# State-space block with LoRA feed-forward on eight cores: ScalarE's decay exponentials and output split in other slots, opening refilled with gate tiles and a LoRA factor, last group reordered

**Profiler page.** How to read it: one execution, slowest core, us unless ns; L and a number is a source line. 1 busy time by engine, 2 the same in 40 slices (tenths; PEclk the granted TensorE clock), 3 DMA queues, 4 the chain that set the end, 5 groups by cost and what they waited for, 6 DMA issues and landing times.

```text
span 485.6 us, 7694 instructions; the slowest of 8 cores (478.2 to 485.6 us)
## 1 busy us (share of the span) xinstructions
PE 452.4 (93%) x2705; PEld 373.9 (77%) x2705; DVE 346.0 (71%) x540; ACT 276.8 (57%) x448; POOL 274.7 (57%) x239
## 2 busy tenths in 40 slices
PE   7894899899989998999999998999999998999994
PEld 3683776678878887888878887888878887888761
DVE  2497778588667876786767767687678766786654
ACT  4555556754865458555855566644845586543610
POOL 5446865466456663468275745567356736665531
PEclk9797989999999999999999999999999999999998
DMA  7764980195236833495228823584348623572000
GB/s 206 237 209 99 279 302 25 47 267 186 89 126 201 196 129 113 149 241 194 86 88 235 238 91 109 163 250 131 88 144 240 213 86 100 133 221 80 2 22 22
DMA packets 39093, 73.27 MB, mean 151 GB/s; under 512 B 4144, under 2 KB 12736, under 8 KB 38672
## 3 DMA queue, kind: packets, MB, share of 16 engines
q1 hardware_dynamic: 38640, 72.18, 49.9%
q10 hardware_dynamic: 288, 0.52, 0.4%
q0 software_dynamic: 128, 0.09, 0.2%
HBM read 72.38 MB, written 0.39 MB: 150 GB/s over the span
## 4 chain that ended last, share of the span: by engine, by line
PE 56%; ACT 16%; DVE 16%; issue 5%; DMA 4%; SPq 1%; POOL 1%; POOLq 0%; ACTq 0%; DVEq 0%
PE bank L375 11%; PE bank L377 11%; PE bank L376 11%; DVE conv L846 10%; PE bank L445 8%; PE bank L459 5%; ACT conv L673 4%; PE bank L432 4%; DMA wgt<-w_gate 3%; ACT conv L686 2%; ACT dec L708 2%; ACT woh L659 2%; PE bank L472 2%; ACT ygh L722 1%; DVE gy L981 1%
## 5 line engine op out<-in xcount | busy, mean ns | idle before, releaser
L846 DVE SCALAR_TENSOR_TENSOR conv<-bank,ctab,conv 128x511 f32<-128x511 f32 (+3 forms) x240 | 169.9, 708 | 103.6 <-ACT conv L673 97.9
L1111 POOL TENSOR_TENSOR wcl<-rawc,wch 128x512 fp32r<-128x512 f32 x77 | 99.8, 1297 | 60.8 <-ACT wch L653 60.8
L375 PE MATMUL bank<-hTh,wch 128*128 128x512 f32 x292 | 123.9, 424 | 8.0 <-DVE conv L846 6.3
L377 PE MATMUL bank<-hTh,wcl 128*128 128x512 f32 x292 | 117.2, 402 | 0.0
L376 PE MATMUL bank<-hTl,wch 128*128 128x512 f32 x292 | 117.2, 401 | 0.0
L1125 POOL TENSOR_SCALAR dT<-conv,ctab 128x128 f32<-128x128 f32 x64 | 49.0, 765 | 98.9 <-ACT conv L686 98.4
L686 ACT ACTIVATE conv<-conv 128x512 f32<-128x512 f32 x64 | 40.5, 632 | 93.7 <-DVE conv L846 93.6
L673 ACT ACTIVATE conv<-bank,ctab 128x512 f32<-128x512 f32 x80 | 59.3, 741 | 52.4 <-PE bank L377 52.0
L1117 POOL TENSOR_TENSOR wol<-rawo,woh 128x1024 fp32r<-128x1024 f32 x30 | 71.5, 2384 | 24.2 <-ACT woh L659 24.2
L375 PEld LDWEIGHTS bank<-hTh,wch 128*128 128x128 f32 x292 | 56.6, 194 | 21.7 <-DVE conv L846 7.0
L445 PE MATMUL bank<-hTo,wgt 128*128 128x128 f32 x512 | 69.6, 281 | 2.5 <-DMA wgt<-w_gate 2.4
(11 more groups left out here) (126 smaller groups left out, 522.9 us busy)
## 6 DMA issues: line engine op xcount, KB each, us to landing
rawc<-w_tiles SPq DMA_DIRECT2D x73, 256.0 KB, 4.0
wgt<-w_gate SPq DMA_DIRECT2D x64, 256.0 KB, 3.3
rawo<-w_out SPq DMA_DIRECT2D x30, 512.0 KB, 4.3
dec<-cs_scr SPq DMA_DIRECT2D x16, 512.0 KB, 6.2
ecsb<-ecs_scr SPq DMA_DIRECT2D x16, 256.0 KB, 5.7
wcc<-w_c SPq DMA_DIRECT2D x8, 256.0 KB, 6.2
lab<-lora_a SPq DMA_DIRECT2D x1, 1024.0 KB, 6.1
lab<-lora_b SPq DMA_DIRECT2D x1, 1024.0 KB, 8.2
```

The costliest lines, as they stand in the source:

```text
L375: nc.tensor.matmul(out_, wh, xh, start=first, stop=False)
L377: return nc.tensor.matmul(out_, wl, xh, start=False, stop=last)
L846: V.scalar_tensor_tensor(out=o, in0=i, scalar=tab(g, w + TAPS - 1 - s), in1=o, op0=ALU.mult, op1=ALU.add).then_inc(done, 1)
L1111: G.tensor_tensor(wcl[:, i % NW].rearrange("p k n -> p (k n)"), rawc[:, i % NRAW, :], wch[:, i % NW].rearrange("p k n -> p (k n)").bitcast ...
```

**Timings so far.**

- times of three runs, us: 485.9, 497.59, 498.98 (median 497.59)
- profiled execution: its own time, us: 487.57
- span of its slowest core (core 1), us: 485.6
- spans of the 8 cores, us: 478.2 to 485.6
- mean granted TensorE clock by core: 0.978 to 0.988
- busy: TensorE (PE): 452.4 us, 93%
- busy: VectorE (DVE): 346.0 us, 71%
- busy: ScalarE (ACT): 276.8 us, 57%
- busy: GpSimd (POOL): 274.7 us, 57%
- chain that ended last, by engine: PE 56%, ACT 16%, DVE 16%, issue 5%, DMA 4%

**Reference program.**

```python
# attention layer (Mamba-2 style), x: (2, 512, 512); 8 groups of 16 heads of 64 channels, chunks of 128 tokens
h = x * rsqrt(mean(x * x) + EPS) * norm_w
gate, hBC, dt = split(h @ in_proj_w.T)            # 8192, 8192 + 1024 + 1024, 128 columns
hBC = silu(causal_conv(hBC, conv_w, conv_b))      # 4 taps
hid, B, C = split(hBC);  dt = softplus(dt + dt_bias);  A = -exp(A_log)
# per chunk: Y_diag = (C B^T * exp(segsum(A dt))) (hid dt); Y_off = C states exp(cumsum(A dt))
y = (Y_diag + Y_off + Dp * hid) * silu(gate)
y = y * rsqrt(mean over the group's 1024 channels(y * y) + EPS) * gnorm_w
x1 = layernorm(x + (x + y @ out_proj_w.T))
# feed-forward: W = kernel + A_eff^T B_eff^T + lora_A_shared^T lora_B_shared^T; A_eff, B_eff = gate-weighted sums of 16 factors
out = layernorm(x1 + x1 @ W + bias)
```

**Modification.**

- Opening: the loads of gate tiles 4 to 7 and of tiles 7 and 8 are issued among the LoRA loads; TensorE forms gate tiles 4 to 7 and the first LoRA factor between the projections of tiles 4 and 5, which in turn moves behind the first two hidden transposes. The first LoRA factor is now summed by four accumulated matmuls with a selector that GpSimd scales by the gate (four small products), instead of one matmul after four GpSimd passes over the factor. `weff` is loaded two slots later. `difference` for group 0 takes head by head with a minimum against 0, and the Abs passes of group 0 are gone; VectorE's first product with the cross term moves from slot 6 to slot 7, the second from slot 8 to slot 9.
- Inner groups: the Abs passes for the next group are in slots 6 and 7 instead of 7 and 8, the Exp passes in slot 7 instead of 8; `split_out` of the fourth pair is in slot 8 instead of 9.
- Last group: `split_out(LAST * NPAIR)` a slot sooner, the two following tile splits behind the last `conv_last`, the column sums in two halves around the last output products, and VectorE's `take_sum(LAST - 1)` behind `apply_gate`.

```diff
@@ -193,7 +193,8 @@
         pa, pcs, pdec, pdtd, pecs = (hflat[:, i:j] for i, j in zip(cuts[:-1], cuts[1:]))
         ones = cbm[:, :]
         colsum = lab[:, 0, 0:D]
-        lsel = zz[:, 0:P]
+        lsel = zz[:, :].rearrange("p (k n) -> p k n", k=KD)
+        lone = sq[:, D:D + P]
         ra, rb = rab[:, 0:D], rab[:, D:]
         la, lb = (lab[:, i].rearrange("p (k o) -> p k o", k=KD) for i in range(2))
@@ -324,13 +325,16 @@
             load_gate(3)
             load_tile(5)
             load_tile(6)
+            load_gate(4)
+            load_gate(5)
+            load_tile(7)
             sp.dma_start(la, lora_a).then_inc(s_la, 16)
-            load_tile(7)
+            load_gate(6)
+            load_gate(7)
+            load_tile(8)
             sp.dma_start(lb, lora_b).then_inc(s_lb, 16)
             sp.dma_start(ra[RANK:2 * RANK, :], lora_as).then_inc(s_lsh, 16)
             sp.dma_start(rb[RANK:2 * RANK, :], lora_bs).then_inc(s_lsh, 16)
-            for k in range(CT // 2, CT - 1):
-                load_gate(k)
             sp.wait_ge(s_cs, NC)
             sp.dma_start(cs_scr, pcs[:, OWN:]).then_inc(s_scr, 16)
@@ -341,14 +345,14 @@
             for g in range(NG):
                 for t in range(NT):
                     n = g * NT + t
-                    if 2 < n < NTILES + CT // 2 - 5:
+                    if 3 < n < NTILES + CT // 2 - 5:
                         load_tile(n + 5)
                     if n == 3:
                         sp.wait_ge(s_scr2, 16)
                         load_growth(0)
-                    if n == 4:
+                    if n == 6:
                         sp.dma_start(weff[:, :, :], ffn_w).then_inc(s_kern, 16)
-                    if t > 1 and n > 4:
+                    if t > 1 and n > 5:
                         load_gate(g * CT + t - 2 + GATE_LEAD)
                     if t == (6 if g == 0 else 3) and g < LAST:
                         load_decay(g + 1, 0)
@@ -514,22 +518,30 @@
                     ins = nc.tensor.matmul(where, part, onec[:, :], start=(i == 0), stop=(i == len(parts) - 1))
                 ins.then_inc(nrm, 1)
 
-            def sum_columns():
-
-                pe.wait_ge(s_weffs, KD)
-                pe.wait_ge(s_onec, 1)
-                pe.wait_ge(hev, NHID)
-                for k in range(KD):
-                    ins = nc.tensor.matmul(bank[2][:, :], onesm[:, :], weff[:, k, :],
-                                           start=(k == 0), stop=(k == KD - 1))
-                ins.then_inc(s_col, 1)
+            def sum_columns(k):
+
+                if k == 0:
+                    pe.wait_ge(s_weffs, KD)
+                    pe.wait_ge(s_onec, 1)
+                    pe.wait_ge(hev, NHID)
+                ins = nc.tensor.matmul(bank[2][:, :], onesm[:, :], weff[:, k, :],
+                                       start=(k == 0), stop=(k == KD - 1))
+                if k == KD - 1:
+                    ins.then_inc(s_col, 1)
 
             def lora_factor(i):
                 pe.wait_ge(s_sel, 1)
-                pe.wait_ge(s_ladd, 2 * (i + 1))
-                need(pe, s_abc, i)
-                nc.tensor.matmul(bank[7][:, :], lsel, (la, lb)[i][:, 0, :], start=True, stop=True
-                                 ).then_inc(s_ab, 1)
+
+                if i == 0:
+                    pe.wait_ge(s_la, 16)
+                    for k in range(KD):
+                        ins = nc.tensor.matmul(bank[7][:, :], lsel[:, k, :], la[:, k, :],
+                                               start=(k == 0), stop=(k == KD - 1))
+                else:
+                    pe.wait_ge(s_ladd, 2)
+                    pe.wait_ge(s_abc, 1)
+                    ins = nc.tensor.matmul(bank[7][:, :], lone, lb[:, 0, :], start=True, stop=True)
+                ins.then_inc(s_ab, 1)
 
             def lora_product(k):
@@ -574,13 +586,14 @@
             cross(0)
             project(3)
             project(4)
-            project(5)
+            for k in range(CT // 2, CT):
+                gate_tile(k)
+            lora_factor(0)
             turn_decays()
             turn_inputs()
             turn_hidden(0)
-            gate_tile(4)
             turn_hidden(1)
-            gate_tile(5)
+            project(5)
 
             for g in range(NG):
@@ -597,13 +610,11 @@
                         form_own(2 * g)
                     if t > 1 and g > 0:
                         gate_tile(g * CT + t - 2)
-                    if n in (6, 7):
-                        gate_tile(n)
                     if n in (9, 10, 11, 12):
                         lora_product(n - 9)
                     project(n)
-                    if n in (6, 7):
-                        lora_factor(n - 6)
+                    if n == 8:
+                        lora_factor(1)
                     if g > 0 and t in (3, 5, 7):
                         project_out((g - 1) * NPAIR + (t - 3) // 2)
                     if g > 1 and t == 1:
@@ -622,13 +633,15 @@
             form_own(2 * LAST + 1, CT // 2 - 1, CT // 2)
             pe.wait_ge(sgd, 2 * NG)
             sum_squares(LAST - 1, gbank[:, 0:1]).then_inc(nrm, 1)
-            sum_columns()
             project_out(LAST * NPAIR + 1)
+            sum_columns(0)
+            sum_columns(1)
             project_out(LAST * NPAIR + 2)
-            project_out(LAST * NPAIR + 3, (0,))
             pe.wait_ge(nev, LAST)
             sum_last(gbank[:, 0:1])
-            project_out(LAST * NPAIR + 3, (1,))
+            project_out(LAST * NPAIR + 3)
+            sum_columns(2)
+            sum_columns(3)
 
             pe.wait_ge(accs, NG)
             for k in range(KD):
@@ -697,15 +710,15 @@
 
             def magnitude(g, h):
 
+                act.wait_ge(dm, (g - 1) * 4 + 2 * (h + 1))
+                nc.scalar.activation(heads(g, h), heads(g, h), ACT.Abs).then_inc(dab, 1)
+
+            def decay(g, h):
                 if g == 0:
                     act.wait_ge(dm0, h + 1)
                 else:
-                    act.wait_ge(dm, (g - 1) * 4 + 2 * (h + 1))
-                nc.scalar.activation(heads(g, h), heads(g, h), ACT.Abs).then_inc(dab, 1)
-
-            def decay(g, h):
-                act.wait_ge(dab, 2 * g + h + 1)
-                nc.scalar.activation(heads(g, h), heads(g, h), ACT.Exp, scale=-1.0).then_inc(dex, 1)
+                    act.wait_ge(dab, 2 * g + h - 1)
+                nc.scalar.activation(heads(g, h), heads(g, h), ACT.Exp, scale=-1.0 if g else 1.0).then_inc(dex, 1)
 
             def squares(a):
                 act.wait_ge(p4, a + 1)
@@ -769,7 +782,10 @@
                                      bias=tails[:, c:c + 1]).then_inc(s_dec, 1)
 
             conv_silu(3)
+            gate_silu(1)
             split_tile(7)
+            act.wait_ge(s_ab, 1)
+            nc.scalar.copy(ra[0:RANK, :], bank[7][0:RANK, :]).then_inc(s_abc, 1)
             conv_silu(4)
             conv_last(5)
 
@@ -787,17 +803,12 @@
                     conv_silu(n - 1)
                     if t == 3:
                         take_cross(g)
-                    if n in (7, 8):
-                        act.wait_ge(s_ab, n - 6)
-                        nc.scalar.copy((ra, rb)[n - 7][0:RANK, :], bank[7][0:RANK, :]).then_inc(s_abc, 1)
-                    if n == 6:
-                        magnitude(0, 0)
-                        magnitude(0, 1)
-                        decay(0, 0)
-                        decay(0, 1)
+                    if n == 9:
+                        act.wait_ge(s_ab, 2)
+                        nc.scalar.copy(rb[0:RANK, :], bank[7][0:RANK, :]).then_inc(s_abc, 1)
+                    if t == 6 and 0 < g < LAST:
+                        magnitude(g + 1, 0)
                     if t == 7 and 0 < g < LAST:
-                        magnitude(g + 1, 0)
-                    if t == 8 and 0 < g < LAST:
                         magnitude(g + 1, 1)
                         decay(g + 1, 0)
                         decay(g + 1, 1)
@@ -809,26 +820,29 @@
                         decay(1, 1)
                     if g > 0 and t in (1, 3, 5):
                         split_out((g - 1) * NPAIR + t // 2)
-                    if g > 0 and t == (7 if g == LAST else 9):
+                    if g > 0 and t == (7 if g == LAST else 8):
                         split_out(g * NPAIR - 1)
+                    if n == NTILES - 2:
+                        split_out(LAST * NPAIR)
                     if g > 0 and t == 5:
                         gate_silu(2 * g)
-                    if t == 9:
+                    if t == 9 and g > 0:
                         gate_silu(2 * g + 1)
-                    if n == NTILES - 1:
-                        split_out(LAST * NPAIR)
-                        split_tile(NTILES + 1)
-                        split_tile(NTILES + 2)
                     conv_last(n)
+                    if n == 6:
+                        decay(0, 0)
+                        decay(0, 1)
+            split_tile(NTILES + 1)
+            split_tile(NTILES + 2)
```

(74 more changed lines are left out.)

**Estimate beforehand.** TensorE, busy for 93% of the span, was taken as the bound. Gains of 5 us (opening), 6 (inner groups) and 2.5 (tail) sum to 13.5, taken as 12 off 486 us: 474 us, between 466 and 484.

**After the run.** New time over old: 1.047, so slower.

The changed kernel takes 508.8 us, the median of 508.29, 508.74, 508.8 and 514.11; the one before takes 485.9 and 487.87 us. The ratio of the means is 1.047, 95% interval 1.035 to 1.060: slower by 4.7%.

A forecast was written before the change was run, and what follows sets the result against it.

The forecast's parts named there:

- the inner groups' term: Inner groups: of 9.0 us of TensorE's waits on ScalarE's SiLU, in 14 places, 6 us go.
- The opening: Opening: about 6.3 + 2.4 + 2 us removed, 2.8 of LoRA work added, new wait about 3 us; net gain 5 us.
- The first steps: Opening: gate tiles (3.4 us) and first LoRA factor (3.68 us) fill TensorE's 6.26 us hole; 2.37 us gate-tile wait goes.
- One new wait: Opening, slot 8: TensorE's first own-chunk product waits for tile 7's taps and the cross product, about 3 us.
- The last group: Tail: half of the column sums leaves the path and the last taps start sooner, 2.5 us gained.
- One of its two terms: Tail: the last taps start about 1 us sooner.
- The other: Tail: half of the 3.68 us of column sums leaves the path.
- The way to the other side: Slot 7's exponentials delay tile 7's last tap 2 us in six groups, opening only trades waits: 490 us; no own chance.

**Why the prediction was wrong.**

The prediction was 474 us, between 466 and 484, with 0.04 on slower by over 2%. The kernel takes 508.8 us, 1.047 times (1.035 to 1.060) that of before. The rows in this section and the next two are those of core 5.

**The main cause: in the inner groups two new collisions with GpSimd add 3.2 us to each group, 53.2 to 56.4 us.** The exponentials' Abs passes moved a slot sooner on ScalarE, but GpSimd does what the first of them reads, the second decay difference, only behind a 2.37 us low part of the output weights. ScalarE then stands 2.8 us in front of the Abs, in six groups 16.6 us, and the last tap of the tile starts that much later. With that one difference moved ahead of the low part an inner group took 54.3 us and the kernel 495.6 us. The other 1.1 us is what the output split in slot 8 costs net: GpSimd's low part then runs beside VectorE's addition of two SBUF tensors, which takes 2.70 instead of 0.69 us. With the split alone put back the kernel took 503.3 us; with both edits it took 489.1 us and a group 53.3 us. So these two explain 20 of the 23 us between 485.9 and 508.8 us.

**The step that failed: the inner groups' term, that with the output split and the exponentials' table switches a slot sooner, where ScalarE has slack, 6 of 9.0 us of waits for the SiLU go.** The six were counted without saying which. ScalarE did have the slack: with the two edits above, and the exponentials still in slot 7, a group takes 53.3 us against 53.2 before. But the step left out who makes the input of the Abs and what stands ahead of that in GpSimd's own queue; in the kernel before, the Abs came a slot later, 2.6 us after the difference was done. It also left out what would run on VectorE beside GpSimd's part of the split. The term counted as 6 us gained was about 20 us lost.

**And the gain itself wasn't to be had in that way.** The wait of 1.0 us at the end of slot 9 does hang on the output split of 1.03 us ahead of the last tap. It came back when the split was put back, and moved to slot 8 the split costs 2.0 us on VectorE. The exponentials a slot sooner, without either collision, took 1.6 us off the waits for the SiLU (8.1 to 6.5 us) and brought 2.6 us of new waits of TensorE, for VectorE's multiplication in slot 8.

**The opening: forecast 5 us shorter, on core 5 it got 3.8 us longer.** Core 5 had the longest opening before: with the inner groups as before, the changed opening takes 66.8 to 68.2 us on the eight cores against 60.1 to 63.1. The first steps were right: the idle stretch of 4.5 us on core 5 (6.3 on core 1) between tiles 4 and 5 is filled, by four gate tiles and a factor of 3.6 us, and the late gate tile is gone. One new wait was named, that for the cross product, at about 3 us; it is 3.3 us. Two weren't: 4.1 us behind VectorE's sixteen differences, which stand in its queue ahead of a hidden tile that TensorE needs, and 2.4 us for ScalarE's copy of the second LoRA factor. The differences were themselves held up: they took 5.41 us, where eight of them ahead of the GpSimd addition took 1.73 us in the kernel with three queue orders moved, so an estimate without it is twice that, 3.5 us. One of the sixteen took 2.43 us, in a GpSimd addition of 2.34 us, where the median is 0.28. Behind the waits matmuls of 128x512 ran at the lower clock, 0.63 us against 0.39; the granted clock was 0.60 from 57.8 to 62 us. That three orders in queues are the cause, and not the added work, was shown by undoing them: with the inner groups as before, VectorE's second eight differences behind the hidden tile, the first product with the cross term a slot sooner and the LoRA products behind their projections, the opening and group 1 together fell by 8 us and the time from 487.6 to 479.7 us. Against the kernel before, these two stretches are then 3 us shorter (114.7 against 117.5 us, medians of the eight cores): the gain was there, behind the three orders.

The first row here is the sixteen differences, the second the GpSimd addition, the third the wait behind them, the fourth that for the cross product, in the changed kernel:

```profile
51.76 5.41 DVE L892 TENSOR_SCALAR dec<-dec,tmq 128x128 f32<-128x128 f32 x16
...
53.38 2.34 POOL L1162 TENSOR_TENSOR lab<-lab 128x1024 f32<-128x1024 f32 x1
...
57.83 0.94 PE L463 MATMUL bank<-cbT,hin 128*128 128x128 f32 x6 [4.14 <-DVE hin L875]
...
67.56 1.09 PE L476 MATMUL bank<-dec,hin 128*64 128x128 f32 x16 [3.34 <-DVE dec L899]
```

**The last group: forecast 2.5 us, measured 3.6 us.** One of its two terms nearly holds: 1 us was forecast from the last taps, and two waits are gone, 0.7 us for the SiLU behind these taps and 0.5 us for the output split, which stands a slot sooner too. The other was mis-sized: half of the column sums, 1.84 us, was to leave the path, but TensorE does all eight passes as before, and what their second half fills is a wait of 0.92 us. The rest, 1.4 us, is the clock, which the forecast didn't have: the feed-forward's eight passes behind the filled wait take 3.70 us instead of 5.11, at a granted clock of 1.00 instead of 0.72. So the number came near in part by luck. Before, then after:

```profile
471.75 0.66 PE L635 MATMUL bank<-id_sb,acc 128*128 128x128 f32 x4 [0.92 <-DVE acc L947]
...
473.08 5.11 PE L640 MATMUL bank<-weff,conv 128*128 128x512 f32 x8 [0.68 <-ACT conv L831]
```
```profile
494.63 1.88 PE L527 MATMUL bank<-weff,onesm 128*128 128x512 f32 x4
...
497.63 3.70 PE L653 MATMUL bank<-weff,conv 128*128 128x512 f32 x8 [0.68 <-ACT conv L843]
```

**The way to the other side** was put at 490 us: the exponentials in slot 7 hold back the last tap of tile 7 by 2 us a group, and the opening only trades waits. The place was nearly right, but the mechanism wasn't: with the second difference early and the split late the exponentials stay in slot 7 and an inner group is 53.3 us. That the opening only trades waits did come true: with opening and last group alone changed the kernel took 487.6 us, 1.0016 times (0.9998 to 1.0033) that of before, which can't be told from no change.

**What to carry to other kernels.**

When an operation moves to an earlier slot, follow its input on the engine that makes it, to what stands ahead in that engine's queue, and ask the same of each operation that now runs beside it on VectorE or GpSimd; slack on the engine that is moved says nothing of either. Filling a hole on the bottleneck moves everything behind it forward, so go through every queue behind the hole for the next thing that it waits for: three queue orders were worth 8 us here, more than the hole of 4.5 to 6.3 us. Where TensorE idles briefly ahead of a dense stretch, independent work placed in the gap can pay twice, once as itself (0.9 us in the last group) and once by the clock of what follows (1.4 us).

**What the runs showed of the hardware.**

VectorE's addition of two SBUF tensors, 128x512, takes 0.69 us alone and 2.70 us when it starts 0.2 us into a GpSimd subtraction of 2.36 us that reads SBUF: it ends 0.5 us behind GpSimd's end, and it shows as a longer instruction, not as idle time. VectorE's busy time thus rose by 1.9 us in a group without one instruction more. The kernel before had a smaller case in most groups: 1.05 us where the addition began 0.8 us into a GpSimd subtraction of 1.3 us. The multiplication in front of it, which has one of its inputs in PSUM, kept its 0.68 us in all 16 cases, though a GpSimd operation ran during part of each. The Trainium skill, page SBUF — State Buffer, section "Who interferes with whom", has the rule: a VectorE instruction with two SBUF inputs contends with a GpSimd instruction that reads SBUF, and the one that comes second blocks. The trace agrees, with the 2.70 us.

The head-by-head subtraction of 128x128, one SBUF input and a scalar per partition, was hit too. In the kernel with three queue orders of the opening moved, eight of them took 1.73 us, with a short GpSimd operation of 0.80 us beside part of them, and the next eight took 3.23 us, started 0.6 us into a GpSimd addition of 2.36 us:

```profile
49.95 1.73 DVE L892 TENSOR_SCALAR dec<-dec,tmq 128x128 f32<-128x128 f32 x8
...
51.56 2.36 POOL L1163 TENSOR_TENSOR lab<-lab 128x1024 f32<-128x1024 f32 x1
...
52.15 3.23 DVE L892 TENSOR_SCALAR dec<-dec,tmq 128x128 f32<-128x128 f32 x8
```
